# Two column groups for the last token tile's down products, and new orders on every engine

**Trace summary.** The page is one execution under the profiler, slowest core; times in us unless marked ns, Lnnn a source line. Parts: engine busy times, 40 slices in busy tenths (PEclk is TensorE's granted clock), DMA queues, the critical chain, the costliest instruction groups (busy, mean ns, idle before and its releaser), DMA issues.

```text
span 68.6 us, 1177 instructions; the slowest of 8 cores (67.9 to 68.6 us)
## 1 busy us (share of the span) xinstructions
PE 61.7 (90%) x349; PEld 50.1 (73%) x349; DVE 54.9 (80%) x162; ACT 39.9 (58%) x100; POOL 35.8 (52%) x69
## 2 busy tenths in 40 slices
PE   0899999999999997997989969999999999999920
PEld 0899999898766984886854648597888898886600
DVE  0039979997799999999999896799999899995020
ACT  0761619203799869999697677957439556333000
POOL 5700090099579079753996619999579073200000
PEclk9999999999999999999999999999999999999999
DMA  0698999999930000000000000000000000002201
GB/s 0 178 228 237 257 305 309 305 281 306 367 143 5 0 0 10 0 5 0 0 0 0 0 0 0 10 0 0 0 0 0 0 0 0 0 10 59 84 0 38
DMA packets 2179, 5.38 MB, mean 78 GB/s; under 512 B 394, under 2 KB 892, under 8 KB 2044
## 3 DMA queue, kind: packets, MB, share of 16 engines
q1 hardware_dynamic: 2028, 5.29, 26.3%
q10 hardware_dynamic: 144, 0.01, 0.2%
HBM read 4.99 MB, written 0.30 MB: 77 GB/s over the span
## 4 chain that ended last, share of the span: by engine, by line
PE 42%; DVE 23%; DMA 18%; issue 6%; SPq 5%; ACT 1%; DVEq 0%
DMA dn_nat<-in_w_down 18%; PE bank L1106 18%; PE bank L1143 12%; DVE mixed L764 8%; PE bank L1059 3%; PE bank L1120 2%; PE bank L1176 2%; SPq L267 2%; DVE s_sb L774 2%; DVE sk_sb L784 2%; DVE bank L678 2%; SPq L271 2%; DVE bank L691 1%; PE bank L1068 1%; PE bank L1003 1%
## 5 line engine op out<-in xcount | busy, mean ns | idle before, releaser
L1106 PE MATMUL bank<-gu_t,x_dqt 128*111 128x512 f32 (+5 forms) x60 | 13.4, 365 | 0.1
L1003 PE MATMUL bank<-ident 128*128 128x128 f32 x70 | 11.6, 337 | 2.0 <-POOL cst L336 2.0
L1003 PEld LDWEIGHTS bank<-ident 128*128 128x128 f32 x70 | 11.0, 248 | 2.6 <-POOL cst L336 2.0
L1106 PEld LDWEIGHTS bank<-gu_t,x_dqt 128*128 128x128 f32 (+2 forms) x60 | 9.5, 183 | 1.8 <-ACT gu_t L557 0.5
L1143 PE MATMUL bank<-dn_t,h_dqt 128*111 128x256 f32 (+5 forms) x36 | 8.8, 380 | 0.0
L1023 PE MATMUL bank<-w_t,patch_t 128*111 128x256 f32 (+2 forms) x36 | 8.3, 379 | 0.0
L309 POOL TENSOR_TENSOR gu_nat<-gu_nat,q_abs 128x768 f32<-128x768 f32 (+1 forms) x3 | 4.6, 1535 | 6.7 <-DVE q_abs L705 6.7
L1044 PE MATMUL bank<-mixed,att_t 128*128 128x111 f32 (+1 forms) x48 | 7.4, 302 | 0.5 <-issue 0.5
L1044 PEld LDWEIGHTS bank<-mixed,att_t 128*128 128x128 f32 x48 | 6.6, 191 | 1.1 <-issue 1.1
L321 POOL TENSOR_TENSOR gu_nat<-gu_nat,q_scale 128x768 f32<-128x768 f32 (+1 forms) x4 | 5.5, 1386 | 3.4 <-DVE gu_nat L315 3.3
L1023 PEld LDWEIGHTS bank<-w_t,patch_t 128*111 128x111 f32 (+2 forms) x36 | 5.9, 165 | 1.8
(11 more groups left out here) (97 smaller groups left out, 132.3 us busy)
## 6 DMA issues: line engine op xcount, KB each, us to landing
gu_nat<-in_w_gate_up SPq DMA_DIRECT2D x3, 384.0 KB, 5.7
att_t<-in_w_mix SPq DMA_DIRECT2D x1, 1024.0 KB, 14.5
w_t<-in_w_embed SPq DMA_DIRECT2D x2, 384.0 KB, 8.4
dn_nat<-in_w_down SPq DMA_DIRECT2D x1, 704.0 KB, 12.7
patch_t<-in_patches SPq DMA_DIRECT2D x1, 363.0 KB, 10.8
patch_t<-in_patches SPq DMA_DIRECT2D x1, 333.0 KB, 8.1
gu_nat<-in_w_gate_up SPq DMA_DIRECT2D x1, 256.0 KB, 12.6
patch_t<-in_patches SPq DMA_DIRECT2D x1, 192.0 KB, 12.7
```

The source lines that it names most:

```text
L1003: nc.tensor.matmul(banks[bank][:, 0:P], ident[:, :], ident[:, :], start=True, stop=True)
L1106: last = nc.tensor.matmul(both(ps[0:n, 0:2 * cn]), x_dqt[a][:, j, k, t0:t0 + n], both(gu_t[w][:, k, :])[:, :, c0:c0 + cn], start=(a == w = ...
```

**Starting point.**

| what | value |
|---|---|
| time, median of 3 runs | 70.5 us (70.41 to 70.5) |
| the profiled execution: its time / its span | 70.44 us / 68.6 us |
| spans of the 8 cores | 67.9 to 68.6 us |
| TensorE matmul busy | 61.7 us, 90% |
| VectorE busy | 54.9 us, 80% |
| ScalarE busy | 39.9 us, 58% |
| GpSimd busy | 35.8 us, 52% |
| granted TensorE clock | 0.999 to 1.0 of full on every core |
| chain that ended last | PE 42%, DVE 23%, DMA 18%, issue 6%, SPq 5% |

**Reference program.**

```python
h = tok(x)                                  # patches @ W.T + b, class token, positions: (64, 37, 256)
h = h + attn(layernorm(h))                  # attn normalizes again, mixes each token with the one before
# attn: K, V, R = three products; S_t = S_{t-1} * decay + K_t; x + (sigmoid(R) * ((S * first + K) * V)) @ Wo.T
h = h + ffn(layernorm(h))

def fp4_quant_dequant(x):                   # blocks of 16 along the last dimension
    scale = max(max(abs(xb)) / 6, 1e-12)
    q = GRID[searchsorted(MID, abs(xb / scale))] * sign(xb) * scale
def fp4_linear(x, w): return fp4_quant_dequant(x) @ fp4_quant_dequant(w).T
def ffn(x):
    hid = silu(fp4_linear(x, w_gate)) * fp4_linear(x, w_up)      # 704 wide
    return fp4_linear(hid, w_down)                               # back to 256
```

**Change tried.** The third tile's down products write their first 128 outputs to partitions 0 to 63 and the other 128 to partitions 64 to 127 of the PSUM tile, as two matmuls of 128 columns for each one of 256 columns. The residual of that tile is laid out in the same way by two copies, the addition is one instruction of 128x128, and the store is one transfer from SyncE's queue and one from ScalarE's. Units 0, 1 and 12 are now rounded with fused instructions; the dequantization of units 0, 9 and 11 moves to VectorE, that of unit 10 to GpSimd. The first patches are loaded ahead of the embedding weights. The jobs of the PSUM banks and the call orders of all four engines are new; so are the filler matmuls (`keep_busy`).

```diff
-FUSED = (6, 7, 8, 11, 13, 14, 15, 16)
+FUSED = (0, 1, 6, 7, 8, 11, 12, 13, 14, 15, 16)
...
             load_positions()
+            load_patches(0)
             load_embed(0)
-            load_patches(0)
...
+                if j == LAST:
+                    sp.dma_start(out_v[FIRST[j]:, 0:P], res[0:HALF, j, 0:P]).then_inc(s_out, 16)
...
+                if j == LAST:
+                    nc.scalar.activation(h2[0:n, j, 0:P], banks[bank][0:n, 0:P], ACT.Copy)
+                    nc.scalar.activation(h2[n:2 * n, j, 0:P], banks[bank][0:n, P:C], ACT.Copy).then_inc(free[bank], 1)
...
+            def store_second_half():
+
+                bank, used = bank_of("dn", LAST)
+                act.wait_ge(free[bank], used + 1)
+                act.dma_start(out_v[FIRST[LAST]:, P:C], res[HALF:2 * HALF, LAST, 0:P]).then_inc(s_out, 16)
...
             def result(j):
-                n = COUNT[j]
+                n, w = (KC * HALF, P) if j == LAST else (COUNT[j], C)
...
-                nc.vector.tensor_tensor(res[0:n, j, :], banks[bank][0:n, 0:C], h2[0:n, j, :],
+                nc.vector.tensor_tensor(res[0:n, j, 0:w], banks[bank][0:n, 0:w], h2[0:n, j, 0:w],
                                         ALU.add).then_inc(free[bank], 1)
...
+                    begin = p == 0 and i == 0
+                    if j < LAST:
+                        last = nc.tensor.matmul(ps[0:n, 0:C], h_dqt[0:rows, j, at, t0:t0 + n], dn_t[0:rows, c, :],
+                                                start=begin, stop=end)
+                        continue
+                    for d in range(KC):
+                        last = nc.tensor.matmul(ps[d * HALF:(d + 1) * HALF, 0:P], h_dqt[0:rows, j, at, t0:t0 + n],
+                                                dn_t[0:rows, c, d * P:(d + 1) * P], start=begin, stop=end)
```

TensorE's order up to the last weight transposes, before and after (`turn_weights(3)` is the last of the four):

```diff
             warm()
-            keep_busy(6, "zt", 0)
-            keep_busy(14, "em", 2)
+            keep_busy(2, "zt", 0)
+            keep_busy(7, "zt", 1)
+            keep_busy(3, "em", 2)
+            keep_busy(6, "wt", 0, 0)
             embed(0)
-            keep_busy(3, "wt", 0, 0)
+            turn_weights(0)
             embed(1)
             turn_z(0)
             embed(2)
-            turn_weights(0)
...
-            keep_busy(1, "wo", 2)
             mix_out(1)
             mix_out(2)
-            keep_busy(3, "wt", 3, 0)
             turn_weights(3)
...
+            keep_busy(3, "gu", 1, 2)
             leave_x_rest(1)
             gate_up(1, 0)
```

VectorE's order ahead of the second embedding's statistics:

```diff
+            others()
             block_max(0)
             block_scale(0)
             block_inverse(0)
             scaled(0)
             block_max(1)
             block_scale(1)
-            magic(0)
-            others()
+            round_fused(0)
             block_inverse(1)
+            back_fused(0)
             scaled(1)
-            back_by_m(0)
-            magic(1)
-            round_by_m(1)
-            back_by_m(1)
+            dequant(0)
+            round_fused(1)
+            back_fused(1)
+            embed_stats(0)
             block_max(2)
-            embed_stats(0)
```

More of the change, by code:

```diff
@@ L300, in _ @@
                 sp.wait_ge(free[bank], used + 1)
-                for r0, r1 in STORES[j]:
-                    sp.dma_start(out_v[FIRST[j] + r0:FIRST[j] + r1, :], res[r0:r1, j, :]).then_inc(s_out, 16)
-            sp.wait_ge(s_out, 16 * sum(len(rows) for rows in STORES))
+                if j == LAST:
+                    sp.dma_start(out_v[FIRST[j]:, 0:P], res[0:HALF, j, 0:P]).then_inc(s_out, 16)
+                else:
+                    for r0, r1 in STORES[j]:
+                        sp.dma_start(out_v[FIRST[j] + r0:FIRST[j] + r1, :], res[r0:r1, j, :]).then_inc(s_out, 16)
+            sp.wait_ge(s_out, 16 * (sum(len(rows) for rows in STORES[:LAST]) + KC))
         def round_unit(engine, seq, u):
@@ L412, in _ @@
             round_by_m(10)
-            round_by_m(9)
+            back_by_m(10)
             back_by_m(9)
-            dequant(9)
-            dequant(11)
+            dequant(10)
+            dequant(12)
             dequant(13)
-            dequant(12)
             dequant(14)
@@ L578, in _ @@
             magnitude(0)
+            first_factors()
+            magnitude(1)
             negative_identity()
-            magnitude(1)
-            first_factors()
             norm(0)
@@ L584, in _ @@
             affine(0)
+            weights_out(0, 0)
             own_part(0, 2)
             own_part(0, 0)
+            norm(1)
+            own_part(0, 1)
+            weights_out(0, 1)
             residual(0)
-            norm(1)
             residual(1)
-            own_part(0, 1)
-            weights_out(0, 0)
             affine(1)
-            weights_out(0, 1)
+            magnitude(3)
+            weights_rest(0, 0)
+            norm(2)
+            residual(2)
             receptance(0)
[L595 to L598, removed]
             affine(2)
             own_part(1, 2)
+            own_part(1, 0)
+            own_part(1, 1)
+            magnitude(4)
             weights_rest(0, 1)
-            own_part(1, 0)
-            magnitude(4)
-            own_part(1, 1)
             receptance(1)
@@ L607, in _ @@
             weights_out(1, 1)
+            silu_table()
+            magnitude(5)
+            x_norm(0)
+            keep_residual(0)
             weights_out(2, 0)
             weights_rest(1, 0)
-            x_norm(0)
             weights_out(2, 1)
-            silu_table()
+            magnitude(6)
             weights_rest(1, 1)
-            magnitude(5)
-            magnitude(6)
-            keep_residual(0)
+            weights_out(3, 0)
             weights_rest(2, 0)
+            weights_out(3, 1)
+            x_out(0)
+            x_norm(1)
             weights_rest(2, 1)
-            x_norm(1)
-            weights_out(3, 0)
-            x_out(0)
             x_rest(0)
-            weights_out(3, 1)
-            magnitude(7)
             keep_residual(1)
@@ L627, in _ @@
             weights_rest(3, 1)
+            magnitude(7)
             gate(0, 0)
@@ L632, in _ @@
             x_out(1)
+            magnitude(8)
+            x_rest(1)
             gate(0, 2)
-            x_rest(1)
-            magnitude(9)
-            magnitude(8)
             gate(1, 0)
             gate(1, 1)
+            magnitude(9)
             magnitude(10)
             x_out(2)
+            down_out(2)
+            x_rest(2)
+            gate(1, 2)
             magnitude(11)
             down_out(0)
-            gate(1, 2)
             down_out(1)
-            x_rest(2)
-            down_out(2)
             magnitude(12)
             magnitude(13)
+            gate(2, 0)
             h_out(0, 0)
+            gate(2, 1)
             h_out(0, 1)
-            gate(2, 0)
-            gate(2, 1)
             magnitude(14)
@@ L657, in _ @@
             magnitude(15)
+            h_out(1, 2)
             magnitude(16)
-            h_out(1, 2)
             h_out(2, 0)
             h_out(2, 1)
+            store_second_half()
         @block.vector
@@ L861, in _ @@
             embed_stats(1)
+            block_scale(5)
             embed_mean(1)
@@ L864, in _ @@
             embed_variances(1)
+            block_max(4)
+            mix(0, 2)
             block_max(3)
-            mix(0, 2)
-            block_scale(5)
+            block_inverse(5)
+            block_scale(3)
+            embed_stats(2)
+            block_inverse(3)
+            embed_mean(2)
             mix(0, 0)
-            block_scale(3)
-            block_inverse(3)
-            embed_stats(2)
+            embed_variances(2)
             scaled(3)
-            embed_mean(2)
             mix(0, 1)
-            embed_variances(2)
+            block_scale(4)
             scan(0)
             sum_and_key(0)
-            block_max(4)
+            block_inverse(4)
             times_value(0)
-            block_scale(4)
             times_receptance(0)
-            block_inverse(4)
-            block_inverse(5)
             scaled(4)
             mix(1, 2)
+            mix(1, 0)
             mixing_stats(0)
+            mix(1, 1)
             magic(3)
-            mix(1, 0)
+            magic(4)
             mixing_mean(0)
@@ L902, in _ @@
             mixing_stats(1)
+            round_fused(6)
             mixing_mean(1)
+            back_fused(6)
+            mixing_variance(1)
+            dequant(6)
+            mixing_stats(2)
             magic(5)
[L905 to L910, removed]
+            mixing_mean(2)
+            mixing_variance(2)
             block_max(7)
-            mixing_mean(2)
             block_scale(7)
-            mixing_variance(2)
             block_inverse(7)
             scaled(7)
+            back_by_m(5)
             round_fused(7)
@@ L919, in _ @@
             hidden(0, 0)
-            block_max(9)
             block_max(8)
-            block_scale(9)
-            block_inverse(9)
-            hidden(0, 1)
             block_scale(8)
             block_inverse(8)
```

(96 more changed lines are left out.)

15 lines of the change are left out of this document (6 added, 9 removed), and 14 rows, old and new, of the table BANK_JOBS.

**Predicted.** TensorE was taken to bound the kernel's end, VectorE the stretch from 17.44 to 36.08 us. The sum 70.5 - 1.3 - 0.15 + 0.3 - 0.2 + 0.3 gave about 69.4 us, 8 times in 10 between 68.6 and 70.6 us.

**Outcome.** Change in run time: -3.7%.

| what | before | after |
|---|---|---|
| time, median (range) | 70.5 us (70.41 to 70.61, 4 runs) | 67.99 us (67.47 to 68.14, 4 runs) |
| ratio after / before | | 0.963, 95% interval 0.9577 to 0.9683 |
| spans of the 8 cores | 67.9 to 68.6 us | 64.9 to 66.2 us |

What follows compares the result with a forecast made beforehand.

Steps and rivals of the forecast that it cites:

- The last products: Third tile's down products at the kernel's end: 2.81 us becomes 1.5 us if both column groups work at once, 1.3 us gained.
- The rival: Last down products: groups don't overlap, 24 records take 2.7 us, time 70.9 us with stalls; slower was given 0.16.
- The addition: VectorE's addition after the last down products: 0.42 us becomes about 0.25 us on 128x128, 0.15 us gained.
- the store: Kernel's end: the same bytes in two transfers on two queues, counted as zero.
- the sum over the new orders: Call orders ahead of the tail: 0.3 us lost, 0.2 us gained at most, 0.3 us lost.
- 0.3 us lost in the front: VectorE before 17.44 us: dequantizing the first weight part adds nearly 1 us where it idled 0.65 us; perhaps 0.3 us lost.
- 0.2 us gained with the fillers: TensorE: 0.94 us of filler before the last weight transposes goes, three fillers come later; 0.2 us gained at most.
- 0.3 us lost to new stalls: VectorE's full queue under the new orders: new stalls may take 0.3 us.
- Nothing for the early transposes: First weight transposes, given room by dropping 0.83 us of filler before the second embedding: no gain, since VectorE bounds that stretch.

**Why the prediction was wrong: the tail was right, the new orders were not.**

**The last products.** The prediction took 1.3 us from six down products that become twelve of 128 columns on two column groups (outputs on partitions 0 to 63 and on 64 to 127), if the groups work at once. That held: they take 1.53 us instead of 2.81 us. With whole products put back in the changed kernel it takes 69.33 us instead of 67.99 us, so this part is worth 1.34 us with the addition. The rival, that each load waits for the array, was tried as well: with both halves on one column group the 24 records take 2.83 us and the kernel 69.26 us. By the Trainium skill ("TensorE: Matmul & The Clock Gate", Part 3 on packing small matmuls), matmuls whose outputs lie on different groups of partitions go to different column groups and run concurrently. The trace agrees, with 64 ns for a record where one group needs 118 ns.

**The addition and the store.** 0.15 us was forecast for the addition, 0.13 us came (0.29 against 0.42 us). The store was counted as zero, and from the end of the addition to the end of the span it is 2.5 us against 2.4 us.

**The step that failed** is the sum over the new orders: 0.3 us lost in the front, 0.2 us gained with the fillers, 0.3 us lost to new stalls, 0.4 us lost in all. They gained 1.3 us: with the products whole and the orders new, the kernel takes 69.33 us and the kernel before 70.64 us on the same chip. The prediction found that VectorE bounded the stretch from 17 to 36 us, but counted only which calls were on its list, and the list is the same. It did not look at how long each took. And since VectorE bounded the stretch, it gave nothing for the first weight transposes, which the new order runs early; but up to 22.5 us TensorE's own list ended as late as VectorE's. The parts of that step:

- *0.3 us lost in the front by the dequantization now on VectorE.* It wasn't lost. In the median of the cores VectorE took up the down weights at 17.13 us in both kernels. On the slowest core it was 17.24 instead of 17.44 us, with 0.23 instead of 0.65 us of idle time ahead of it.
- *Nothing for the early transposes.* (The mixing adds to each token a share of the one before it, for the keys, the values and the receptance of the attention; TensorE then multiplies each of them by its weights. The first group is the first token tile, the second the other two.) In the old kernel TensorE ran the transposes from 21.38 us on, just ahead of the first mixing product, which was the keys' and had to wait for a mixing that ended at 22.33 us. In the new one the transposes are gone from there and the receptance's product comes first, and it starts 0.74 us earlier (21.46 against 22.20 us in the median). It keeps most of that (21.70 us) when the keys' mixing is put back under GpSimd.
- *The fillers.* Dropping 0.94 us of filler before the last weight transposes helped: from the second mixing output to the first gate and up product it is now 4.98 us instead of 5.41 us. The stage with the three new ones is 0.5 us longer. The balance is near zero, 0.2 us had been forecast; neither was tried by itself.
- *Stalls of a full VectorE queue, 0.3 us.* It was the old order that stalled. Its mixing instructions, which read two tensors from SBUF, stood still while GpSimd ran a large two-input instruction: one took 1.72 us instead of 0.3 us, the twelve 6.2 us, in the new order 3.7 us. The Trainium skill ("GPSIMD Engine Reference", Key points) says that GpSimd shares its SBUF interfaces with VectorE and contends with VectorE instructions that have two SBUF inputs; the trace agrees, with 1.72 us on VectorE beside 1.71 us on GpSimd, and with a maximum and a reciprocal on one input that aren't slowed.

**The main cause of the 2.5 us**, then: 1.34 us from two column groups that work at once, and 1.31 us from orders (together 2.65 us, since the kernel before took 70.50 us beside the changed kernel and 70.64 us beside the run with whole products). The orders bring the second mixing output forward by 1.8 us (33.97 against 35.80 us in the median of the cores); the stage with the new fillers gives 0.5 us back, and a late load on the slowest core takes some more (it waited 1.01 us for the mixing weights). Of that second part 0.65 us (0.3 to 1.2 us by the interval) is shown by itself: the second group's mixing clear of GpSimd's rounding, and ScalarE's own parts for it (the terms that the mixing adds to) in a row, put into the old kernel, made 69.95 us of 70.60 us, and brought the stage from that group's products to its output from 6.59 to 5.79 us, near the new kernel's 5.74 us. The reverse, the mixing put back under GpSimd in the new kernel, costs 3.5 us (71.53 us); on most cores the granted clock fell there too, but a core that kept it still began its last products 2.4 us late.

**What stays open** is the other 0.65 us. It arises ahead of the second group: its first product starts 0.98 us earlier, that of the first group 0.74 us. Two moves that were tried gained nothing. The first group's mixing of the keys taken out from under GpSimd made that group later in the old order, which needs the keys first (70.22 us with it and the second group's moves, 69.95 us with the second group's moves alone). Six weight transposes taken out from ahead of the second group's products left 70.26 us, since TensorE then waited there for the mixing. The rows point at a pair instead: early transposes of the first weight part, and the receptance first instead of the keys. In the old kernel TensorE, held by the transposes, and the keys' mixing reach the first product together, at about 22.3 us on the slowest core, so lifting one alone would leave the other; with both lifted the first product starts 0.74 us earlier. That the keys' mixing must also be clear of GpSimd shows in the 71.53 us. This is read from rows; the pair was not tried in the old kernel. ScalarE's order for the first group and the fused units were not tried either; the front, where the fused units act, is hardly earlier (the third tile's embedding starts at 18.36 against 18.45 us).

**What to carry to other kernels.**

Where an engine holds a stage, don't read only which calls it runs but how long equal ones take: a minimum of 0.29 us beside a maximum of 1.72 us is time that an order can win, and the culprit is what the neighbour engine ran in the same moment. A lifted standstill pays only if the next engine in the chain is ready for it; of two alike in this kernel one paid 0.65 us together with a reorder on ScalarE, the other, as it was tried, nothing. Look also for two engines that reach a point within 0.3 us of each other, as TensorE and VectorE do at 22.3 us in the old kernel: by the rows, freeing only one of them would gain next to nothing. And the end of this kernel was the surest place to gain: what was saved in its last products and its last addition, 1.41 us by the rows, arrived in the time as 1.34 us, because only the store lay behind it.

**What was not expected of the hardware.**

- Float32 products of 128 rows on two column groups of 64 run side by side, and their doubled weight loads don't stand in the way: 24 loads of 128x64 ended within 1.29 us, 54 ns each, where 12 had spread over 2.35 us between the longer products.
- An idle time of TensorE can be followed by a loss larger than itself. After 1.52 us of waiting at 24 to 25.7 us, and in another kernel after waits of 0.72 and 0.90 us, the granted clock fell to the lower level (1.2 of 2.4 GHz) and 1.12 us of work took 2.01 us, 1.55 us took 2.76 us. The length of the wait did not decide it: the changed kernel's slowest core waited 1.01 us at 22.3 us and kept its clock, in the first of these kernels one core kept it after 1.87 us, and in the second three cores kept it after the same waits of 0.72 and 0.90 us. By the Trainium skill ("TensorE: Matmul & The Clock Gate", What's actually happening), the lower level is the default and activity releases it; the runs agree as far as that both falls came behind idle time.
- The reorder moved the bound of the first group's products on some cores to a load: the mixing weights, last in the queue, came at 22.3 us on the slowest core of the changed kernel, and TensorE had waited 1.01 us for them.
